# Rectifying by heads in the first iteration, and gather units and top-16 lists a block earlier in the second

**Profiler page.** The page is one execution under the profiler, slowest core; times in us unless marked ns, Lnnn a source line. Parts: engine busy times, 40 slices in busy tenths (PEclk is TensorE's granted clock), DMA queues, the critical chain, the costliest instruction groups (busy, mean ns, idle before and its releaser), DMA issues.

```text
span 5759.9 us, 121515 instructions
## 1 busy us (share of the span) xinstructions
PE 3766.1 (65%) x49160; PEld 2464.2 (43%) x49160; DVE 3369.1 (58%) x9976; ACT 3330.7 (58%) x2902; POOL 3775.5 (66%) x3972
## 2 busy tenths in 40 slices
PE   4776577767776777767776777677776777433323
PEld 2454244444444444444444444444443444222213
DVE  5887466655666566566665566566656566344421
ACT  2543488747774877657774877477775777200000
POOL 0000437777777777777777777777777777777775
PEclk7888688878887888878887888788887888655555
DMA  1000112222222222222222222222222222222221
GB/s 27 2 1 10 30 29 53 54 61 55 53 55 62 54 53 55 63 53 54 54 54 62 54 53 54 62 54 53 54 63 53 54 53 54 53 54 53 53 54 36
DMA packets 144096, 282.11 MB, mean 49 GB/s; under 512 B 74512, under 2 KB 75664, under 8 KB 143504
## 3 DMA queue, kind: packets, MB, share of 16 engines
q0 software_dynamic: 126976, 260.30, 17.9%
q1 hardware_dynamic: 16528, 13.68, 0.8%
HBM read 272.71 MB, written 1.02 MB: 48 GB/s over the span
## 4 chain that ended last, share of the span: by engine, by line
POOL 31%; PE 20%; issue 17%; ACT 15%; DVE 15%; DMA 1%; SPq 0%; DVEq 0%; POOLq 0%; ACTq 0%; PEldq 0%
POOL g_rows L377 31%; ACT ring L425 14%; PE psum L620 10%; DVE ring L1045 5%; DVE at_eq L985 2%; DVE at_eq L983 2%; PE psum L696 1%; PE psum L700 1%; PE psum L627 1%; PE psum L603 1%; DVE code L987 1%; PE psum L519 1%; PE psum L497 1%; ACT sm L414 1%; PE psum L705 1%
## 5 line engine op out<-in xcount | busy, mean ns | idle before, releaser
L377 POOL DMA_INDIRECT g_rows<-in_tables,idx x3968 | 3775.3, 951 | 1936.4 <-issue 1811.2
L425 ACT ACTIVATE ring<-qp,nx1t 128x1984 f32<-128x1984 f32 x1580 | 2933.4, 1941 | 381.7 <-PE psum L620 210.0
L620 PE MATMUL psum<-ring,wpat 128*32 128x248 f32 x32768 | 2201.2, 431 | 915.4 <-ACT ring L425 588.7
L620 PEld LDWEIGHTS psum<-ring,wpat 128*32 128x32 f32 x32768 | 1177.3, 125 | 1837.5 <-ACT ring L425 640.5
L1045 DVE TENSOR_SCALAR ring<-qp,x1t 128x1984 f32<-128x1984 f32 x468 | 1044.2, 2268 | 83.5 <-PE psum L620 74.5
L497 PE MATMUL psum<-g_rows,wz 128*32 128x128 f32 x7936 | 322.4, 306 | 605.7 <-DMA g_rows<-in_tables,idx 570.5
L414 ACT ACTIVATE sm<-psum,small 124x124 f32<-124x124 f32 (+1 forms) x256 | 103.8, 410 | 1003.8 <-DVE small L1014 976.3
L815 DVE COPY acc<-psum 128x128 f32<-128x128 f32 (+1 forms) x256 | 73.6, 287 | 947.6 <-PE psum L497 923.7
L497 PEld LDWEIGHTS psum<-g_rows,wz 128*32 128x32 f32 x7936 | 263.2, 123 | 671.7 <-issue 610.4
L822 DVE COPY kvt<-psum 128x128 f32<-128x128 f32 (+1 forms) x256 | 72.5, 283 | 606.0 <-PE psum L506 594.1
L939 DVE FIND_INDEX8 ti<-tv,e_keys 124x8 uint32<-124x64 f32 (+1 forms) x1536 | 295.6, 215 | 1.3 <-issue 1.3
(11 more groups left out here) (168 smaller groups left out, 3517.4 us busy)
## 6 DMA issues: line engine op xcount, KB each, us to landing
g_rows<-in_tables,idx POOLq DMA_INDIRECT x3968
ring<-in_x SPq DMA_DIRECT2D x32, 279.0 KB
ring<-in_xT SPq DMA_DIRECT2D x8, 128.0 KB
out_h<-outb SPq DMA_DIRECT2D x32, 31.0 KB
wqh<-in_wqvT SPq DMA_DIRECT2D x2, 128.0 KB, 2.8
wvf<-in_wqvT SPq DMA_DIRECT2D x2, 128.0 KB, 2.8
wvb<-in_wqvT SPq DMA_DIRECT2D x2, 128.0 KB, 2.9
wqo<-in_wqT SPq DMA_DIRECT2D x2, 128.0 KB, 3.1
```

The source lines that it names most:

```text
L377: nc.gpsimd.indirect_dma_start(g_rows[:, u % SLOTS, i, :], None, tables, bass.IndirectOffsetOnAxis(idx[:, t, at_tok:at_tok + 1], 0))\
L425: ins = nc.scalar.activation(d[:, j % RING, g, :].rearrange("p (h a b) -> p h a b", h=H, a=QA), qp[:, :, :, :].rearrange("p a h b -> p h a ...
L620: ins = mm(s_of(h, slice(32 * g, 32 * g + 32)), wpat[:, h, 15 - j:47 - j], d[:, j % RING, g, h * NW:h * NW + NW], start=(j == 0 and h % 2 ...
```

**Old kernel.**

| What | us |
|---|---|
| median of 3 runs | 5746.39 (5743.68 to 5755.41) |
| profiled execution, its own time | 5762.44 |
| its span | 5759.9 |
| GpSimd busy | 3775.5 (66%), and 1811.2 idle before an issue |
| TensorE busy | 3766.1 (65%) |
| VectorE busy | 3369.1 (58%) |
| ScalarE busy | 3330.7 (58%) |
| first gather, last gather issued | 607.1, 5711.2 |
| one gather, and the gap behind it | 0.951 (mean), 0.30 |
| one block of iteration 0 (bias copy at 338.09 to the next at 447.32) | 109.2 |
| one rectified tile on ScalarE | 1.94 |
| second longest wait of GpSimd for TensorE | 16.4 |

**Reference program.**

```python
h = tok(x)                       # window-9 additive attention, 248 positions left
h = h + attn(layernorm(h))       # 8 heads, logits -sum_w |q - k| / 8, softmax with one extra zero
h = h + ffn(layernorm(h))        # product keys:
#   sim = q . pk_keys; top-16 of 64 on both halves; top-16 of the 16 x 16 sums
#   k, v = sum of 16 gathered rows of keys_table, values_table, weighted by softmax
#   causal attention of q with these k, v per head, then Wo
```

**Change tried.** Three things. In iteration 0 VectorE writes the rectified tile in the order heads, a, b and reads the queries in that order; later iterations keep the order a, heads, b on both sides. In iteration 1 the 23 units are put on 23 of the 29 slots from the first block on (`EARLY`), where they stood on the last 23 of 32. And in iteration 1 block k makes the list of tile k + 1, where it made that of tile k; its last block makes none. The list of tile 0 is made in the head as before.

```diff
+EARLY = {HEAD_UNITS + i * (PU - HEAD_UNITS) // (PU - LATE): i for i in range(PU - LATE)}
...
         def unit_at(p, slot, near, far):
 
+            if near and not far:
+                return (p - 1, EARLY[slot] // TU, EARLY[slot] % TU) if slot in EARLY else None
             back, t, u = unit_of(slot)
             return (p - back, t, u) if (near if back == 1 else far) else None
...
+        def list_at(p, k, near, far):
+            if not near or (k == BLOCKS - 1 and not far):
+                return None
+            t = k if far else k + 1
+            return 4 * (p - 1) + t, t, t > 0
...
             def blk(p, k, now, near, far):
-                n, q, tile = BLOCKS * p + k, 4 * (p - 1) + k, tile_at(p, k, near, far)
+                n, lst, tile = BLOCKS * p + k, list_at(p, k, near, far), tile_at(p, k, near, far)
+                q, t, fresh = lst or (None, None, False)
...
-                    if near and k and j == 1:
+                    if fresh and j == 1:
                         if now:
                             act.wait_ge(s["av_ready"], n + 1)
                         copy_sims(q)
...
             def rectify(n, at, j, near):
                 first = act_tiles(near)[j]
                 if first < GR:
                     dve.wait_ge(s["quad_free"], n * STEPS + j + 1)
                     for g in range(first, GR):
-                        ins = V.tensor_scalar(d[:, j % RING, g, :].rearrange("p (h a b) -> p a h b", h=H, a=QA),
-                                              qp[:, :, :, :], x1t[:, at + g * STEPS + j:at + g * STEPS + j + 1], 0.0, ALU.subtract, ALU.max)
+                        dst = d[:, j % RING, g, :].rearrange("p (h a b) -> p h a b", h=H, a=QA)
+                        src = qp[:, :, :, :].rearrange("p a h b -> p h a b")
+                        if near:
+                            dst, src = dst.rearrange("p h a b -> p a h b"), qp[:, :, :, :]
+                        ins = V.tensor_scalar(dst, src, x1t[:, at + g * STEPS + j:at + g * STEPS + j + 1], 0.0,
+                                              ALU.subtract, ALU.max)
                     ins.then_inc(s["quad_dve"], 1)
...
-                    if near and not early:
-                        if j == 2 and k:
+                    if lst:
+                        if j == 2 and fresh:
                             steps = topk(q)
```

More of the change, by code:

```diff
@@ L432, in blk @@
                         copy_sims(q)
-                    if near and j == (KEYS_EXP if k else KEYS_EXP_FIRST) and not (k == 0 and not far):
+                    if lst and j == (KEYS_EXP if fresh else KEYS_EXP_FIRST):
                         exp_kept(q)
@@ L440, in blk @@
                     act.wait_ge(s["av_ready"], n + 1)
-                    if near:
+                    if lst:
                         act.wait_ge(s["topk_done"], q + 2)
@@ L607, in blk @@
             def blk(p, k, now, near, far):
-                n, q, tile = BLOCKS * p + k, 4 * (p - 1) + k, tile_at(p, k, near, far)
-                bias = BIAS_AT if k else BIAS_AT_FIRST
+                n, lst, tile = BLOCKS * p + k, list_at(p, k, near, far), tile_at(p, k, near, far)
+                q, t, fresh = lst or (None, None, False)
+                bias = BIAS_AT if k or fresh else BIAS_AT_FIRST
                 if now:
@@ L641, in blk @@
                             pe.sem_inc(s["s_ready"], 1)
-                    if near and k and j == 0:
+                    if fresh and j == 0:
                         if now:
@@ L645, in blk @@
                         pe.wait_ge(s["idx_ready"], q)
-                        if tile_at(p, k - 1, near, far):
+                        if k and tile_at(p, k - 1, near, far):
                             pe.wait_ge(s["y_read"], 4 * (p - 2) + k + 3)
-                        sims(q, k)
+                        sims(q, t)
                     if j in UNIT_AT:
@@ L655, in blk @@
                     if tile:
-                        pair, t = tile
-                        c = 4 * pair + t
+                        pair, ct = tile
+                        c = 4 * pair + ct
                         if j == TILE_AT:
@@ L660, in blk @@
                                 pe.wait_ge(s["at_read"], 4 * n + 1)
-                            if near and (k or now):
+                            if lst and (k or now):
                                 pe.wait_ge(s["sims_read"], q + 2)
                             pe.wait_ge(s["y_read"], c + 1)
-                            tile_weights(c, t, n, now)
+                            tile_weights(c, ct, n, now)
                         if j == TILE_AT + 1:
-                            tile_keys(c, t)
+                            tile_keys(c, ct)
                         if j in HEADS_AT:
-                            causal_scores(c, t, HEADS_AT.index(j))
+                            causal_scores(c, ct, HEADS_AT.index(j))
                         if j - 2 in HEADS_AT:
-                            causal_turn(c, t, HEADS_AT.index(j - 2))
+                            causal_turn(c, ct, HEADS_AT.index(j - 2))
                         if j == STEPS - 1:
-                            causal_y(c, t)
-                    if near and j == (KEYS_TURN if k else KEYS_TURN_FIRST) and not (k == 0 and not far):
+                            causal_y(c, ct)
+                    if lst and j == (KEYS_TURN if fresh else KEYS_TURN_FIRST):
                         if now:
@@ L677, in blk @@
                 if now:
-                    attend(n, q if near else None, 4 * tile[0] + tile[1] if tile else None)
+                    attend(n, q, 4 * tile[0] + tile[1] if tile else None)
             def attend(n, q, c):
@@ L1044, in rectify @@
                     for g in range(first, GR):
-                        ins = V.tensor_scalar(d[:, j % RING, g, :].rearrange("p (h a b) -> p a h b", h=H, a=QA),
-                                              qp[:, :, :, :], x1t[:, at + g * STEPS + j:at + g * STEPS + j + 1], 0.0, ALU.subtract, ALU.max)
+                        dst = d[:, j % RING, g, :].rearrange("p (h a b) -> p h a b", h=H, a=QA)
[4 more added lines that the diff above has]
+                                              ALU.subtract, ALU.max)
                     ins.then_inc(s["quad_dve"], 1)
             def blk(p, k, now, near, far, steps):
-                n, q, tile = BLOCKS * p + k, 4 * (p - 1) + k, tile_at(p, k, near, far)
-                early = k == 0 and not far
-                bias = BIAS_AT if k else BIAS_AT_FIRST
+                n, lst, tile = BLOCKS * p + k, list_at(p, k, near, far), tile_at(p, k, near, far)
+                q, at_list, fresh = lst or (None, None, False)
+                bias = BIAS_AT if k or fresh else BIAS_AT_FIRST
                 cn = blkc
@@ L1105, in blk @@
                         dve.wait_ge(s["v_done"], n + 1)
-                    if near and not early:
-                        if j == 2 and k:
+                    if lst:
+                        if j == 2 and fresh:
                             steps = topk(q)
-                        for _ in islice(steps, (KEYS_AT if k else KEYS_AT_FIRST).get(j, 0)):
+                        for _ in islice(steps, (KEYS_AT if fresh else KEYS_AT_FIRST).get(j, 0)):
                             pass
-                        at_turn = KEYS_TURN if k else KEYS_TURN_FIRST
+                        at_turn = KEYS_TURN if fresh else KEYS_TURN_FIRST
                         if j == at_turn:
@@ L1115, in blk @@
                         if j == at_turn + 1:
-                            keys_turned(q, k)
+                            keys_turned(q, at_list)
                 if tile:
```

**After the run.** Faster: a run takes 2.3% less time than it did.

The kernel after takes 5617.24 us (median of 4 runs, 5616.56 to 5619.32) against 5745.03 us before (5743.47 to 5755.41): a ratio of 0.9774 with a 95% interval of 0.9757 to 0.9791, 128 us less. The forecast was 5569 us with a range to 5630: the side was right, the gain 48 us too large. The profiled execution took 5619.32 us, its span is 5617.3 us.

A forecast was written before the change was run, and what follows sets the result against it. The prediction took GpSimd's chain of gathers to set the end: an earlier first gather saves 112 us and shorter waits net 65 us, so 5746 - 112 - 65 = 5569 us, range 5515 to 5630.

The forecast's parts named there:

- GpSimd sets the end: GpSimd gathers without pause from 606.7 to 5711.2 us except waits of 74.9 and 50.3 us; only earlier start or shorter waits save.
- The first iteration: VectorE's rectifying limits iteration 0; by heads, steps reach 4.2 us, blocks fall from 109.2 to about 81 us, saving 112 us.
- The waits: Early units and lists remove most of GpSimd's 57.5, 16.4 and 26.4 us waits; after some returns, net 65 us saved.
- The spread: In the second iteration, 23 units over 29 slots come every 21 us against 19.4 us of gathers, returning 30 to 40 us.

**Why the side was right and the gain too large.**

The kernel works through its pairs of sequences one iteration each. In the steps of an iteration VectorE and ScalarE rectify tiles and TensorE sums them, and VectorE also writes the index lists by which GpSimd, a pair behind, gathers table rows, 496 gathers a pair; TensorE weighs these in units of 16 and so frees GpSimd's buffers.

**The main cause.** The gain is the first iteration's: VectorE's rectified tile, written and read by heads, takes 1.25 us where it took 2.27 us, so GpSimd's chain of gathers begins at 477 us and not at 607 us. With this order alone and the old units and lists the kernel took 5629.46 us, a ratio of 0.9776 to the kernel before, against 0.9774 for the whole change. All the rest of the change is worth little: from first to last gather 14 us by the profiles of the kernels before and after (5104.1 and 5089.9 us), 11 us of it before the first gather of pair 1.

**That GpSimd sets the end: right.** After the change too its gathers follow one another from 477.0 to 5566.9 us with 117 us of waits, and the span ends 50 us after the last. When the second list of each pair came some 15 us later, the waits grew by 67 us and the time by 65 us.

**The first iteration: right in kind, near in size partly by luck.** The forecast said that VectorE's rectifying sets the pace of the first iteration, and that a faster tile hands the pace to ScalarE or TensorE. That is what happened: TensorE became the busiest engine (from 200 to 300 us it is busy for 91.5 us, VectorE for 69.7). The sizes do not follow from the figures that the forecast gave. It called the old tile 1.04 ns per element, where 2268 ns for 1984 elements are 1.14 ns; 1.04 ns is what the tile adds per element to the same instruction's form with 4 elements, which took 207 ns before the change ((2268 - 207) / 1980). It took 0.56 ns per element from smaller forms of the same instruction and a tile of 1.25 us; that rate gives 1.11 us by itself, and about 1.34 us if it is added to the 512 ns of the form with 512 elements. Measured was 1.25 us. And 16 steps that fall from 5.3 to 4.2 us shorten a block by 18 us, four blocks by 70 us; the forecast had 28 and 112 us.

Measured, a step fell from 5.9 to 3.73 us. The old step was longer than forecast, since the 32 us from which it was read stop before the wait behind the sixth step. The new one was shorter, since ScalarE has two tiles only in every other step and one in between, so that its 3.9 us set no pace: TensorE works 3.45 us a step and waits 0.28 us for ScalarE. The block fell from 109.2 to 267.49 - 189.78 = 77.7 us, and the first gather came 130 us earlier. TensorE's granted clock in the stretches from 90 to 400 us was 0.94 to 0.98; before, when TensorE waited for VectorE again and again (9.7 us in the 32 of the earlier trace rows), it was 0.85 to 0.88. The forecast had no term for the clock, and no run shows what the difference was worth.

Why the order by heads is the faster one was not shown. It changes both sides of the instruction: the old order writes runs of 8 elements at a stride of 248 and reads in a row, in 2.27 us; the order by heads writes in a row and reads runs of 8 elements at a stride of 64, in 1.25 us. No run changes one side alone. That the order by heads would run at the rate of the smaller forms was the author's estimate.

**The waits: the step that failed.** The forecast said that early units and lists take away most of three waits of 57.5, 16.4 and 26.4 us (100 us), that 30 to 40 us come back because the 23 units are spread over 29 slots, and that 65 us stay saved. The three waits did go, and 92 us came back: 63.4 us for TensorE in the second iteration and the start of the third, and 28.6 us at the first list of pair 1. In this program that list is made when the second iteration is over and the third's first block is at its step 11. It was ready 716 us after the first list of pair 0, where before the change it was 725 us; GpSimd has 620 us of gathers in between. So some 95 us of waiting are bound to fall there, and the forecast never asked when the next pair's first list would be ready. From its first gather to the first of pair 1 GpSimd needed 727 us before and 716 us after: 11 us saved, and not 65.

The time still fell into the forecast range because it is wide and the two errors pull opposite ways: by the profiles the first iteration gave 18 us more than the 112 forecast, the waits 54 us less than the 65.

The spread is not the reason. With the 23 units in a row the waits inside the iteration gathered into one of 67.7 us, their total was 115.7 us against 117.4 us, and the kernel took 5626.13 us (ratio 0.9776); the first list of pair 1 then came 725 us after that of pair 0, so that the spread is what brings it 9 us forward. When one of ScalarE's tiles was left out of most steps of the second iteration, its four blocks took 469 us instead of 523, the list of pair 1 came 50 us earlier, and the kernel took 5570.53 us, 47 us less by medians and 51 us less from first to last gather. ScalarE is the busiest engine in three of these four blocks (105 to 108 us of 120 to 137 us), and nothing in the change touched that.

**What stays open.** With units and lists changed alone the kernel measured 0.9968 (0.9952 to 0.9984) of the time before, 24 us by medians, of which the first iteration's own variation is an unknown part. Why the old order's first iteration varies (first gather at 592.4 us in one run, at 607.1 us in another) was not settled; the granted clock differed there, 0.91 against 0.88 from 300 to 400 us. The spans of the two profiles differ by 142.6 us where the medians differ by 128: the profiled execution of the kernel before, with 5762.44 us, was a long one, perhaps for the same reason. No run has the order by heads in the later iterations, where GpSimd gathers beside VectorE; what it would do there is not shown.

**What to carry to other kernels.**

When a queue that sets the end waits early in the program, ask before removing the wait what the queue will need next, and when the rest of the program can have it ready: here the work between two lists takes 715 to 725 us in every order tried, and an engine with 620 us of work in it waits the rest. Starting the whole chain earlier was worth nearly its full size here: 130 us at the first gather, 128 us in the time. An elementwise instruction whose access pattern can be reordered for free should have its time per element compared with the same instruction's other shapes in the profile: here the reordered tile took 1.25 us where it took 2.27 us.

**What the runs showed of the hardware.**

Reading runs of 8 f32 elements at a stride of 64, and writing in a row, cost VectorE no more per element in the first iteration than its smaller forms: between 512 elements (506 ns) and 1984 (1.25 us) the difference is 744 ns for 1472 elements, 0.51 ns each, where the forms of 248 and 512 elements differ by 0.55 ns each.

Packing VectorE's work into fewer steps did not bring its result forward: with the parts of the first list of pair 1 moved two steps earlier, it was ready 715 us after the list of pair 0, against 716 us.
